# Sort pass with steps of 5 tiles a block, code rows laid without gaps, and three sets of spare rows

**Trace summary.** One profiled execution on the slowest core, in us unless ns is written; L12 is line 12 of the kernel. 1 busy time (PEld: TensorE's weight loads), 2 busy tenths in 40 slices (PEclk: granted clock), 3 DMA queues, 4 the chain that ended last, 5 costly groups with the idle time before them and its releaser, 6 DMA issues. The chain is left out here.

```text
span 15891.3 us, 428525 instructions
## 1 busy us (share of the span) xinstructions
PE 9700.6 (61%) x142367; PEld 7833.6 (49%) x142367; DVE 11611.9 (73%) x22487; ACT 7709.0 (49%) x18097; POOL 8565.2 (54%) x8427
## 2 busy tenths in 40 slices
PE   1000000000000058869999979879977999999998
PEld 0000000000000046658888866656656888888887
DVE  4444555544445468878888878878887999999998
ACT  2333343333333346646666646656653555555554
POOL 1777777777777779941111139989981111111111
PEclk8555555555555579989999989999998999999999
DMA  8334444444344457742222238767772233332232
GB/s 223 122 116 130 137 143 143 143 141 130 117 126 134 141 172 220 219 134 107 106 104 105 107 119 226 225 190 226 226 191 69 84 85 85 84 84 84 84 85 69
DMA packets 1827907, 2159.88 MB, mean 136 GB/s; under 512 B 1047305, under 2 KB 1485147, under 8 KB 1789883
## 3 DMA queue, kind: packets, MB, share of 16 engines
q1 hardware_dynamic: 1704605, 2116.25, 44.4%
q0 software_dynamic: 120960, 41.13, 1.6%
q10 hardware_dynamic: 2078, 0.15, 0.0%
HBM read 1705.51 MB, written 451.28 MB: 136 GB/s over the span
## 5 line engine op out<-in xcount | busy, mean ns | idle before, releaser
L688 POOL DMA_INDIRECT rec<-sort_ring,sort_idx x3648 | 4015.5, 1101 | 1638.9 <-issue 1457.8
L1366 DVE TENSOR_TENSOR e_full<-e_feats,e_masks 128x1280 bf16<-128x1280 bf16 x3537 | 2787.9, 849 | 237.8 <-ACT e_feats L1323 196.5
L783 PE MATMUL sort_ps_count<-sort_hot,upper_b 128*128 (+1 forms) x918 | 149.8, 324 | 4404.9 <-DVE sort_hot L844 4404.9
L1266 PE MATMUL e_acc<-e_full,e_sel 128*128 128x384 bf16 (+1 forms) x11760 | 2118.0, 327 | 355.9 <-DVE e_full L1366 355.9
L783 PEld LDWEIGHTS sort_ps_count<-sort_hot,upper_b 128*128 128x128 bf16 x918 | 95.4, 105 | 4436.5 <-issue 4263.8
L741 ACT ACTIVATE sort_apart<-iota,sort_codes 128x128 bf16<-128x128 f32 x3920 | 1190.1, 387 | 1890.8 <-DVE sort_codes_t L939 1703.5
L1518 PE MATMUL e_acc<-e_outer,e_sel 128*128 128x272 f32 x7840 | 1895.9, 397 | 3.9 <-DVE e_outer L1613 3.9
L1321 ACT CAST e_masks<-e_kind 128x1280 bf16<-128x1280 fp8e4 x1179 | 1482.6, 1257 | 773.4 <-DVE e_full L1366 733.0
L1233 POOL TENSOR_SCALAR e_lo<-iota_b,e_src_lo 128x128 bf16<-128x128 bf16 x1470 | 1675.9, 1140 | 0.0
L1518 PEld LDWEIGHTS e_acc<-e_outer,e_sel 128*128 128x128 f32 x7840 | 1458.6, 190 | 280.9 <-issue 4.1
L1232 POOL TENSOR_SCALAR e_hi<-iota_b,e_src_hi 128x98 bf16<-128x98 bf16 x1470 | 1533.9, 1043 | 59.9 <-POOL e_src_lo L1228 59.9
(11 more groups left out here) (456 smaller groups left out, 23954.7 us busy)
## 6 DMA issues: line engine op xcount, KB each, us to landing
e_hot<-stream SPq DMA_DIRECT2D x888, 480.0 KB, 3.7
stream<-sort_made SPq DMA_DIRECT2D x98, 2568.0 KB
e_sel<-stream SPq DMA_DIRECT2D x1176, 160.0 KB, 2.4
e_st<-stream SPq DMA_DIRECT2D x99, 1888.0 KB, 7.3
sheaf_gather<-stream SPq DMA_DIRECT2D x393, 384.0 KB, 3.1
e_hot<-stream SPq DMA_DIRECT2D x294, 448.0 KB, 3.5
sort_rows_dst<-scr SPq DMA_DIRECT2D x98, 1300.0 KB
sort_rows_code<-scr SPq DMA_DIRECT2D x196, 422.5 KB
```

Source lines behind the costliest of these rows:

```text
L688: nc.gpsimd.indirect_dma_start(out=rec[q], out_offset=bass.IndirectOffsetOnAxis(ap=idx[:, s, q, c:c + 1], axis=0), in_=ring[:, s, q, c, :] ...
L1266: last = mm(acc[h][:, 0:cols_all], now[:, n * P:(n + 1) * P], full[q & 1][:, n, :], start=j == 0, stop=j == NT - 1)
L1366: last = v.tensor_tensor(full[q & 1][:, :, 0:cols].rearrange("p j (t k f) -> p j t k f", t=TYPES, k=3)[:, :, :, k, :], feats[q & 1][:, :, ...
```

**Old kernel.**

| what | value |
|---|---|
| time, median of three | 15,900.82 us |
| the profiled execution: its own time / its span | 15,893.11 / 15,891.3 us |
| VectorE busy in the span | 11,611.9 us (73%) |
| GpSimd busy in the span | 8,565.2 us (54%) |
| TensorE busy in the span | 9,700.6 us (61%) |
| first and last scatter start (L688) | 317.6 / 5,657.1 us |
| GpSimd busy in 2834 to 3040 us | 156.16 of 206 us |
| VectorE busy in 2834 to 3040 us | 106.56 of 206 us |
| ScalarE busy in 2834 to 3040 us | 79.50 of 206 us |

**Task.**

```python
src = jnp.concatenate([_s, _d, _loop])          # 200000 + 200000 + 12500
dst = jnp.concatenate([_d, _s, _loop])
_o = jnp.argsort(dst, stable=True)
src, dst = src[_o], dst[_o]
...
x = _layernorm(x + _L0_gnn_ref(x, src, dst, edge_type_8, ...), axis=-1)
x = _layernorm(x + _L1_gnn_ref(x, edge_attr_16, ..., src, dst, 12500), axis=-1)
x = _layernorm(x + _L2_gnn_ref(x, ..., edge_index, edge_type_8), axis=-1)
x = _layernorm(x + _L3_gnn_ref(x, edge_index, ...), axis=-1)
```

**Patch.** A step takes 5 tiles of each block instead of 6, and the division by `C` follows. The DRAM scratch is split into one for destinations (pitch 130) and one for codes (pitch 128), `rows_code` has a pitch of 128, and the codes start at column 64 of `codes`, whose width is 128 instead of 96. Scatters alternate between the two semaphores by their number over all steps (`s * C + c`) since `C` is odd, and the last tile of a step has a third set of spare rows. Core of the diff:

```diff
@@ -37,11 +37,12 @@
 G = 4
 Q = 4
 QUADS = -(-BLOCKS // Q)
-C = 6
+C = 5
 RING = 8
 AHEAD = 3
+SPARE = 3
 HOT_RING = 4
-CODE_W = 96
+CODE_W = P
 PITCH = P + 2
 SEL_CHUNK = 8
 ATTR_TILES = TILES
@@ -72,8 +73,8 @@
 HID = 64
 EPS = 1e-5
 EVEN = "the count is even, and the loop goes by twos"
-SIXTH = 1366
-assert all((n >> 1) * SIXTH >> 12 == n // C for n in range(TILES + C))
+FIFTH = 3277
+assert all(n * FIFTH >> 14 == n // C for n in range(TILES + C)) and (TILES + C) * FIFTH < 1 << 24
 BOUNDED = "a block's range ends with the last tile, and a step or two of pads follow"
 
 
@@ -405,9 +406,8 @@
                 link(v.tensor_scalar(span_i[:, 1:2], span_i[:, 0:1], G.bit_length() - 1, None, ALU.arith_shift_right))
                 v.tensor_scalar(span[:, 4:5], span_i[:, 1:2], 2.0, None, ALU.max)
                 link(v.tensor_scalar(span_i[:, 2:3], span[:, 3:4], float(C - 1), float((AHEAD + 1) * C), ALU.add, ALU.max))
-                link(v.tensor_scalar(span_i[:, 2:3], span_i[:, 2:3], 1, None, ALU.arith_shift_right))
-                link(v.tensor_scalar(span_i[:, 2:3], span_i[:, 2:3], SIXTH, None, ALU.mult))
-                link(v.tensor_scalar(span_i[:, 2:3], span_i[:, 2:3], 12, None, ALU.arith_shift_right))
+                link(v.tensor_scalar(span_i[:, 2:3], span_i[:, 2:3], FIFTH, None, ALU.mult))
+                link(v.tensor_scalar(span_i[:, 2:3], span_i[:, 2:3], 14, None, ALU.arith_shift_right))
                 v.memset(need[:, :, :], float(AHEAD + 1))
                 v.memset(start_tile[:, :, :], 0.0)
                 v.tensor_copy(span[:, 5:6], span_i[:, 2:3]).then_inc(span_ready, 1)
@@ -472,7 +472,7 @@
                 v.memset(m.ones_b[:, :], 1.0)
 
 
-def sort_pass(nc, m, e, attr, rec, stream, tail, scr):
+def sort_pass(nc, m, e, attr, rec, stream, tail, scr_dst, scr_code):
 
     with ExitStack() as ctx:
         sb = lambda n, shape, dt=F32: ctx.enter_context(nc.sbuf_tensor(f"sort_{n}", shape, dt))
@@ -501,7 +501,7 @@
         turned = sb("turned", [P, CODE_W])
         codes_t = sb("codes_t", [P, Q, CODE_W], F16)
         rows_dst = sb("rows_dst", [P, NT, PITCH], F16)
-        rows_code = sb("rows_code", [P, NT, PITCH], F16)
+        rows_code = sb("rows_code", [P, NT, P], F16)
         apart = sb("apart", [P, 2, SEL_CHUNK, P], BF16)
         made = sb("made", [P, 2, ST_BYTES // 2], BF16)
         spill_f = sb("spill_f", [1, Q])
@@ -533,7 +533,7 @@
         THIRD = GROUPS // 3
         SEL_CHUNKS = NT // SEL_CHUNK
         LAST_BASE = float((QUADS - 1) * P * NT)
-        READY = 6 + C + Q
+        READY = 4 + 2 * C + Q
         SLACK = AHEAD - 1
 
         def third(w):
@@ -595,22 +595,24 @@
                     sp.sem_inc(sp_passed, 1)
                     for k in range(4):
                         at = slice(32 * k, 32 * k + 32)
-                        sp.dma_start(scr[q][:, at].rearrange("(k r) s -> r k s", r=32),
-                                     codes_t[at, q, :].rearrange("r (k s) -> r k s", s=32)).then_inc(scr_in[q], 16)
+                        for n, out in enumerate((scr_dst[q], scr_code[q])):
+                            cols = slice(n * CODE_W // 2, (n + 1) * CODE_W // 2)
+                            sp.dma_start(out[:, at].rearrange("(k r) s -> r k s", r=32),
+                                         codes_t[at, q, cols].rearrange("r (k s) -> r k s", s=32)).then_inc(scr_in[q], 16)
 
                 def spread_dst(n, b, q):
-                    sp.wait_ge(scr_in[q], n * 64 + 64)
+                    sp.wait_ge(scr_in[q], n * 128 + 128)
                     sp.sem_inc(sp_passed, 1)
                     sp.wait_ge(sel_t_made, b + 1)
                     sp.sem_inc(sp_passed, 1)
-                    sp.dma_start(rows_dst[:, :, :], scr[q][0:NT, :].partition_broadcast(P)).then_inc(dst_in, 16)
+                    sp.dma_start(rows_dst[:, :, :], scr_dst[q][0:NT, :].partition_broadcast(P)).then_inc(dst_in, 16)
 
                 def spread_codes(b, q):
                     for w in range(3):
                         sp.wait_ge(codes_used, b * 3 + w + 1)
                         sp.sem_inc(sp_passed, 1)
                         js = third(w)
-                        sp.dma_start(rows_code[:, js, :], scr[q][NT + js.start:NT + js.stop, :].partition_broadcast(P))\
+                        sp.dma_start(rows_code[:, js, :], scr_code[q][js, :].partition_broadcast(P))\
                             .then_inc(code_in[w], 16)
 
                 def store(b, h):
@@ -643,7 +645,7 @@
                 sp.sem_inc(stored, 64)
                 sp.wait_ge(ring_made, READY)
                 for q in range(Q):
-                    sp.dma_start(scr[q][:, :], rows_dst[0:CODE_W, 0, :]).then_inc(scr_zeroed, 16)
+                    sp.dma_start(scr_dst[q][:, :], rows_dst[0:CODE_W // 2, 0, :]).then_inc(scr_zeroed, 16)
                 sp.wait_ge(scr_zeroed, 16 * Q)
                 load_attrs(0)
                 with sp.Fori(0, QUADS - 1) as n:
@@ -679,7 +681,8 @@
                         pool.wait_ge(idx_ready, u + s + 2)
                         pool.sem_inc(passed, 1)
                         for c in range(C):
-                            pool.wait_ge(landed[c & 1], u * (16 * Q * C // 2) + (s * C // 2 + c // 2) * (16 * Q))
+                            at = s * C + c
+                            pool.wait_ge(landed[at & 1], u * (16 * Q * C // 2) + (at >> 1) * (16 * Q))
                             if c == 1:
                                 pool.sem_inc(scattered, 1)
                             else:
@@ -687,7 +690,7 @@
                             for q in range(Q):
                                 nc.gpsimd.indirect_dma_start(
                                     out=rec[q], out_offset=bass.IndirectOffsetOnAxis(ap=idx[:, s, q, c:c + 1], axis=0),
-                                    in_=ring[:, s, q, c, :], in_offset=None).then_inc(landed[c & 1], 16)
+                                    in_=ring[:, s, q, c, :], in_offset=None).then_inc(landed[at & 1], 16)
                 for k in range(2):
                     pool.wait_ge(landed[k], end * (16 * Q * C // 2))
                     pool.sem_inc(passed, 1)
@@ -813,9 +816,9 @@
                 v.memset(zero_rec[:, :], 0.0).then_inc(ring_made, 1)
                 for c in range(C):
                     v.tensor_scalar(earlier[:, c, :], m.iota[:, 0:C], float(c), None, ALU.is_lt).then_inc(ring_made, 1)
-                for k in range(2):
-                    v.tensor_scalar(trash.rearrange("p q (c k) -> p k q c", k=2)[:, k, :, :],
-                                    m.trash_row[:, :].unsqueeze(2).to_broadcast([P, Q, C // 2]), float(k * P + P * NT), None,
+                for c in range(C):
+                    spare = SPARE - 1 if c == C - 1 else c & 1
+                    v.tensor_scalar(trash[:, :, c], m.trash_row[:, :].to_broadcast([P, Q]), float(spare * P + P * NT), None,
                                     ALU.add).then_inc(ring_made, 1)
                 for q in range(Q):
                     v.tensor_scalar(key_bias[:, :, q], m.minus_first[:, 0:QUADS], float(Q * NT), -float(q * P * NT), ALU.mult, ALU.add)\
@@ -932,7 +935,7 @@
                     dve.wait_ge(sel_made, n * (Q * SEL_CHUNKS) + SEL_CHUNKS)
                     v.tensor_scalar(codes[:, q, 0:NT], recb[:, q, :, D + 2:D + 3].squeeze(2), m.minus_first[:, bass.ds(b, 1)],
                                     None, ALU.add).then_inc(codes_step, 1)
-                    v.tensor_copy(codes[:, q, NT:2 * NT], recb[:, q, :, D + 1:D + 2].squeeze(2)).then_inc(codes_step, 1)
+                    v.tensor_copy(codes[:, q, CODE_W // 2:CODE_W // 2 + NT], recb[:, q, :, D + 1:D + 2].squeeze(2)).then_inc(codes_step, 1)
                     dve.wait_ge(codes_step, b * 3 + 2)
                     v.transpose(turned[:, :], codes[:, q, :]).then_inc(codes_step, 1)
                     dve.wait_ge(codes_step, b * 3 + 3)
@@ -960,10 +963,10 @@
                         dve.wait_ge(code_in[w], b * 16 + 16)
                         dve.sem_inc(dve_passed, 1)
                         for k in range(SPREAD):
-                            last = v.tensor_scalar(hot3[:, js, k, :], rows_code[:, js, 0:P], m.code_of[:, k:k + 1], None, ALU.is_equal,
+                            last = v.tensor_scalar(hot3[:, js, k, :], rows_code[:, js, :], m.code_of[:, k:k + 1], None, ALU.is_equal,
                                                    saturate=False)
                         if w == 2:
-                            last = v.tensor_scalar(now[:, (HOTS - 1) * P:HOTS * P], rows_code[:, SELF, 0:P], m.code_of[:, 0:1], None,
+                            last = v.tensor_scalar(now[:, (HOTS - 1) * P:HOTS * P], rows_code[:, SELF, :], m.code_of[:, 0:1], None,
                                                    ALU.is_equal, saturate=False)
                         last.then_inc(codes_used, 1)
                     dve.wait_ge(tail_made, b + 1)
@@ -2467,8 +2470,9 @@
     tables = [dram(f"table{n}", (NODE_PAD, D)) for n in range(4)]
```

(7 more changed lines are left out.)

**After the run.** The edit saved 2.7% of the run time.

The kernel after takes 15,461.35 us (median of eight, 15,449.23 to 15,499.95) against 15,903.28 us before (eight runs, 15,892.11 to 15,912.31). The ratio is 0.9728 with an interval of 0.9717 to 0.9739: 442 us faster. The profiled execution took 15,469.21 us, its span 15,467.4 us. Nearly all of the gain lies in the sort: the spans of the two profiled executions differ by 424 us. The records of the last quad are asked for at 5,157.48 us instead of 5,587.17 us, and what follows the sort keeps its length: from the first memset behind it to the end, 10,229 us after and 10,224 us before.

A forecast was written before the change was run, and what follows sets the result against it. The prediction took GpSimd's scatters to bound the sort, the other 10,200 us unmoved. Its sum was 15,901 - 127 - 430 + 10 = 15,354 us, put at 15,370 for surfacing waits, range 15,300 to 15,560.

The forecast's parts named there:

- Gapless code rows stop a VectorE instruction from holding up the scatters: Sort, code comparison L963: without gaps it runs at the single rate, about 1.8 us each, scatters beside it at 0.97.
- 430 us back from that: Sort, scatters beside the code comparison L963: no longer slowed, they return about 4.4 us a block, 430 us.
- 16 us: Sort: some waits for landed scatters will surface, moving the sum from 15,354 to 15,370 us.
- 127 us from fewer scatters: Sort steps: 7 of 5 tiles a quad, 175 steps, 3,500 scatters for 3,600; 100 x 1.27 = 127 us less.
- VectorE pays within its idle time: VectorE in the sort: 26 us more a quad plus some 2 us for the seventh step, within its idle 55 us.
- The last two blocks: End of the sort: the last two blocks end about 10 us later.
- A block that touches 36 tiles: Rival, sort steps: 176 steps, rounded to 184 with eight pad steps, about 165 us dearer, 15,530 us; chance 0.3.
- at the old rate: Rival, code comparison L963: it keeps its rate and its blocking of scatters, 15,784 us; chance 0.07.
- at the slower one: Rival, L963: single rate but still blocks, 3 us more a block, 294 us, 16,080 us; slower overall had chance 0.04.

**Why the prediction came out right, and what it mis-sized.**

The forecast was 15,370 us with a range of 15,300 to 15,560; the time is 15,461 us. The direction, the bound and the mechanism held, but two terms were wrong in opposite directions and partly made up for each other. That the time fell into the range is in part luck: with the layout's term at its measured 199 us and every other term as forecast, the sum would have been 15,601 us, above the range.

**The main cause.** The sort runs at the pace of GpSimd's scatters, 0.97 us each and 0.30 us between two, and the change leaves fewer of them and stretches them less: 3,520 of 996 ns on average in place of 3,648 of 1,101 ns. The gain has two parts. With the 5-tile step alone (the code rows kept at a pitch of 130) the kernel took 15,648.5 us, 257 us less than before; with the gapless code rows alone it took 15,706.0 us, 199 us less. Both together give 442 us.

**Gapless code rows stop a VectorE instruction from holding up the scatters: right.** The nine comparisons of a block against the code rows went from 1.06 to 1.86 us each, as forecast (about 1.8), and the scatters beside them from 1.80 to 0.97 us. That the faster form is what holds them up was shown by forcing it on the other comparison: with the destination rows cut into 38 and 2, it fell from 5.4 to 2.8 us, a scatter beside it took 3.08 us, and the kernel became 176 us slower.

**430 us back from that: mis-sized.** Before, the 3,648 scatters were busy 488 us more than at 0.967 us each. The forecast put nearly all of that, 430 us, down to the code comparison without a row that splits it. Summed over every scatter of the trace longer than 1 us, by the VectorE instruction that it overlaps most, 332 us lay beside the code comparison (3.4 us a block, not 4.4) and 151 us beside the step's own comparison, product and reduction, which the layout doesn't touch. Then part was given back. GpSimd's waits (its idle time less 0.305 us a scatter and less the wait for the first one) rise with the gapless rows by 92 us with 6 tiles and by 102 us with 5; the forecast had put 16 us there. The likely reason is that scatters that are no longer held reach their wait for earlier scatters sooner. Net the layout is worth 187 us (with 5 tiles) to 199 us (with 6). That these waits are for earlier scatters was tried: with four groups of scatters in flight instead of two they fell from 287 us to none, and the kernel after, so changed, took 15,217.1 us in place of 15,461 us. The rest of the expected gain, and more, lay in that wait.

**127 us from fewer scatters: the count was right, the term was half of it.** The forecast counted 175 steps in place of 150, and the trace has them: 3,500 scatters in place of 3,600, the others being pads behind the last quad. But the smaller step gained 257 us alone and 245 us on top of the layout. By the traces, the scatters were also held less: by 92 us with the gapped rows, of which 77 us beside the steps' own VectorE instructions (151 to 74 us), and by 86 us with the gapless ones, of which 85 us there (178 to 93 us). The waits fell by 28 and 18 us. The sum is 127 + 92 + 28 = 247 us for the step alone and 127 + 86 + 18 = 231 us on top of the layout; 10 to 14 us I cannot place. Why the steps hold less was read from the overlap, not tried in a run, and narrower instructions are not the whole of it: from 6 tiles to 5 a step's comparison and its product both became 0.16 us shorter, but with the gapped rows the scatters that begin beside the product exceed 0.967 us by 0.33 us on average in place of 0.64, and those beside the comparison by 0.14 in place of 0.45 us. Where in the instruction the scatters begin must count too. The new order of the two semaphores and the third set of spare rows came with the smaller step and were not tried apart from it.

**VectorE pays within its idle time: right.** It was busy 106.6 us of a 206 us window before and 136.5 of 193 after, 30 us more where some 28 were forecast (the code comparison became 0.80 us dearer, not 0.7, and 9 x 0.7 x 4 is 25 us, not 26). Its idle time for a quad's records shrank from about 55 to 22 us a quad, but not to nothing. The last two blocks were forecast to end 10 us later; it was 1 us.

**The rivals.** A block that touches 36 tiles, with eight more steps of pads for it (15,530 us), would have shown as 176 steps; there are 175. The two rivals in which the code comparison goes on holding up the scatters, at the old rate or at the slower one, fell with the scatters' 0.97 us beside it.

**What to carry to other kernels.**

Where GpSimd issues the DMAs and sets the pace, a VectorE instruction off the critical path can be worth making slower: compare the duration of the same scatter beside each kind of VectorE instruction before calling one harmless. Attribute the excess instruction by instruction; a total such as 488 us seldom belongs to one of them. And when a hold is taken away, look at the next wait of the same engine (here the depth of two in flight, worth 244 us), because part of the gain moves there.

**What the runs showed of the hardware.**

- Instructions with two tensor inputs stretch scatters too. In the timeline of before, 3149 to 3154 us, a scatter that begins beside the product L866 takes 1.68 us, and the next one, beside instructions of 0.3 us and less, 0.98. It is the product that holds it and not the reduction L872 that it also overlaps: from 3358.96 us on, a scatter beside the reduction alone takes 0.96 us.

```profile
3151.23 1.15 DVE L866 TENSOR_TENSOR sort_before<-sort_hot,sort_cum 128x960 f32<-128x960 f32 x1
3151.54 1.68 POOL L688 DMA_INDIRECT rec<-sort_ring,sort_idx  x1 [0.30 <-DMA rec<-sort_ring,sort_idx]
...
3152.41 1.15 DVE L872 TENSOR_REDUCE sort_rank<-sort_before 128x24 f32<-128x960 f32 x1
...
3153.53 0.98 POOL L688 DMA_INDIRECT rec<-sort_ring,sort_idx  x1 [0.30 <-issue]
...
3358.96 1.15 DVE L872 TENSOR_REDUCE sort_rank<-sort_before 128x24 f32<-128x960 f32 x1
3358.99 0.96 POOL L688 DMA_INDIRECT rec<-sort_ring,sort_idx  x1 [1.21 <-DMA rec<-sort_ring,sort_idx]
```

- A scatter held by such an instruction ends 0.84 us after that instruction ends: 3151.54 + 1.68 is 0.84 us behind 3151.23 + 1.15, and over the 238 scatters of the sort before that were held by a step's product or comparison the median is 0.84 us too. So the hold is as long as what is left of the instruction when the scatter begins, less about 0.13 us.
- One instruction of 2.8 us at the double rate held a scatter for 2.1 us, while nine of 1.06 us in a row held the scatters of a block for 3.4 us together: some 4.6 scatters a block overlap them most, and they take 1.70 us on average, most of them 1.80.
- TensorE's granted clock in the sort was 0.5, the 1.2 GHz level, in the profiled execution of before and 1.00, the 2.4 GHz level, in that of after, while TensorE was busy 13.6 us of a quad in both. No effect on the time shows: executions of after with a mean clock over the span of 0.816 to 0.817 took 15,456.57 to 15,490.41 us, and with 0.976 to 0.979 15,449.23 to 15,499.95 us.
